# Feed-forward with 4-bit blocks: rounding constants from ScalarE, the addition on VectorE, h one round behind

## What was changed

For both x and h, the seventh step of the scales (the constant as a product on VectorE) goes. ScalarE computes Relu(MAGIC * e - MAGIC) from the masked exponent e, which is the constant less its smallest value; for x a second ScalarE pass adds MAGIC. VectorE adds: for x constant and value, for h constant, MAGIC and value in one instruction. GpSimd only subtracts; for h it subtracts the constant without MAGIC, and VectorE takes MAGIC away in the instruction that multiplies by the scales. The Relu and the addition of h of round r-1, and GpSimd's subtraction, stand in body r, the Relu first in ScalarE's list.

```diff
 x_round on GpSimd
-nc.gpsimd.tensor_tensor(xn[:], xn[:], magic[:], ALU.add).then_inc(pool_x, 1)
-pool.wait_ge(pool_x, 2 * r + 1)
 nc.gpsimd.tensor_tensor(xn[:], xn[:], magic[:], ALU.subtract).then_inc(pool_x, 1)
...
 h_round on GpSimd
-nc.gpsimd.tensor_tensor(xn[:], xn[:], magic[:], ALU.add).then_inc(pool_h, 1)
-pool.wait_ge(pool_h, r + 1)
 nc.gpsimd.tensor_tensor(xn[:], xn[:], magic[:], ALU.subtract).then_inc(h_q, 1)
...
 body of GpSimd
+if exists(r - 1):
+    h_round(r - 1, 1 - par)
 if exists(r + 2):
     x_round(r + 2)
 if exists(r - 2):
     inverse_deviation(r - 2)
-if exists(r):
-    h_round(r, par)
...
 ScalarE
+def x_magic(r):
+    act.wait_ge(x_chain, 7 * r + 6)
+    magic = qx["magic"][0]
+    nc.scalar.activation(magic[:], magic[:], ACT.Relu, scale=MAGIC, bias=magic_col[:, 1:2]).then_inc(x_magic_ok, 1)
+    act.wait_ge(x_magic_ok, 2 * r + 1)
+    nc.scalar.activation(magic[:], magic[:], ACT.Identity, bias=magic_col[:, 0:1]).then_inc(x_magic_ok, 1)
+
+def h_magic(r, par):
+    act.wait_ge(h_chain, 7 * r + 6)
+    magic = qh["magic"][par]
+    nc.scalar.activation(magic[:], magic[:], ACT.Relu, scale=MAGIC, bias=magic_col[:, 1:2]).then_inc(h_magic_ok, 1)
...
 body of ScalarE
+if exists(r - 1):
+    h_magic(r - 1, 1 - par)
 if exists(r):
     gates(r, (2, 3))
+if exists(r + 2):
+    x_magic(r + 2)
 if exists(r - 1):
     h_turned_out(r - 1)
 if exists(r + 1):
...
 VectorE
+def x_add(r):
+    dve.wait_ge(x_magic_ok, 2 * r + 2)
+    xn, magic = qx["xn"][0], qx["magic"][0]
+    nc.vector.tensor_tensor(xn[:], xn[:], magic[:], ALU.add).then_inc(x_chain, 1)
+
+def h_add(r, par):
+    dve.wait_ge(h_magic_ok, r + 1)
+    xn, magic = qh["xn"][par], qh["magic"][par]
+    nc.vector.scalar_tensor_tensor(xn[:], magic[:], MAGIC, xn[:], ALU.add, ALU.add).then_inc(h_chain, 1)
...
 h_scale on VectorE
-nc.vector.tensor_tensor(h_hat[:].rearrange("p t (b k) -> p (t b) k", k=BK), qh["xn"][par][:].rearrange("p (b k) -> p b k", k=BK),
-                        per_block(qh["scale"][par], HB_), ALU.mult).then_inc(h_hat_ok, 1)
+nc.vector.scalar_tensor_tensor(h_hat[:].rearrange("p t (b k) -> p (t b) k", k=BK), qh["xn"][par][:].rearrange("p (b k) -> p b k", k=BK),
+                               MAGIC, per_block(qh["scale"][par], HB_), ALU.subtract, ALU.mult).then_inc(h_hat_ok, 1)
...
 body of VectorE
+for t in range(QT):
+    if exists(r):
+        product(r, t)
+    if t == 1 and exists(r - 1):
+        h_add(r - 1, 1 - par)
+    if exists(r + 2):
+        x_measure(r + 2, (range(0, 2), range(2, 4), range(4, 6), ())[t])
 if exists(r):
-    for t in range(QT):
-        product(r, t)
-        if exists(r + 2):
-            x_measure(r + 2, (range(0, 2), range(2, 5), range(5, 7), ())[t])
     h_measure(r, par, range(0, 1))
 if exists(r - 1):
     h_scale(r - 1, 1 - par)
+if exists(r + 2):
+    x_add(r + 2)
 if exists(r - 2):
     statistics(r - 2)
 if exists(r):
-    h_measure(r, par, range(1, 7))
+    h_measure(r, par, range(1, 6))
```

More of the change, by code:

```diff
@@ L1581 @@
 HALF_ULP_DOWN = 1.0 - 2.0 ** -23
+MAGIC = 0.75 * 2.0 ** 23
 def quantizer_buffers(sb, name, blocks, buffers=1):
@@ L1617, in fp4_scales @@
         if step == 6:
-            v.tensor_scalar(magic[:], magic[:], 1.0, 0.75 * 2.0 ** 23, ALU.max, ALU.mult).then_inc(done, 1)
+            v.tensor_scalar(magic[:], magic[:], 1.0, MAGIC, ALU.max, ALU.mult).then_inc(done, 1)
 def fp4_ffn(nc, x_all, w_gate, w_up, w_down, out):
@@ L1646, in fp4_ffn @@
         cst = sb("cst_f", [P, 3, QT])
+        magic_col = sb("magic_col", [P, 2])
         ps_g = ps("ps_g", [P, 2, 512])
@@ L1654, in fp4_ffn @@
                  "x_chain", "f_pool_x", "x_hat_ok", "x_turned", "xT_ok", "gate_ps", "up_ps", "silu_ok", "h_ok",
-                 "h_chain", "f_pool_h", "h_q", "h_hat_ok", "h_turned", "hT_ok", "down_ps", "f_chain", "f_var_ok",
+                 "h_chain", "x_magic_ok", "h_magic_ok", "h_q", "h_hat_ok", "h_turned", "hT_ok", "down_ps", "f_chain", "f_var_ok",
                  "f_pool", "f_rstd_ok", "y_f_ok", "limits_ok")
@@ L1658, in fp4_ffn @@
          x_chain, pool_x, x_hat_ok, x_turned, xT_ok, gate_ps, up_ps, silu_ok, h_ok,
-         h_chain, pool_h, h_q, h_hat_ok, h_turned, hT_ok, down_ps, f_chain, var_ok,
+         h_chain, x_magic_ok, h_magic_ok, h_q, h_hat_ok, h_turned, hT_ok, down_ps, f_chain, var_ok,
          pool_f, rstd_ok, y_ok, limits_ok) = (sem(n) for n in names)
@@ L1701, in _ @@
                 nc.gpsimd.memset(cst[:, 2], -1.0).then_inc(consts, 1)
-                pool.wait_ge(consts, 3)
+                nc.gpsimd.memset(magic_col[:, 0:1], MAGIC).then_inc(consts, 1)
+                nc.gpsimd.memset(magic_col[:, 1:2], -MAGIC).then_inc(consts, 1)
+                pool.wait_ge(consts, 5)
                 def x_round(r):
@@ L1709, in x_round @@
                     xn, magic = qx["xn"][0], qx["magic"][0]
-                    nc.gpsimd.tensor_tensor(xn[:], xn[:], magic[:], ALU.add).then_inc(pool_x, 1)
-                    pool.wait_ge(pool_x, 2 * r + 1)
                     nc.gpsimd.tensor_tensor(xn[:], xn[:], magic[:], ALU.subtract).then_inc(pool_x, 1)
-                    pool.wait_ge(pool_x, 2 * r + 2)
+                    pool.wait_ge(pool_x, r + 1)
                     nc.gpsimd.tensor_tensor(x_hat[:].rearrange("p (b k) -> p b k", k=BK), xn[:].rearrange("p (b k) -> p b k", k=BK),
@@ L1748, in _ @@
             def _(act):
+                def x_magic(r):
[8 more added lines that the diff above has]
+                    nc.scalar.activation(magic[:], magic[:], ACT.Relu, scale=MAGIC, bias=magic_col[:, 1:2]).then_inc(h_magic_ok, 1)
+                act.wait_ge(consts, 5)
+                x_magic(0)
                 act.wait_ge(w_turned, 1)
@@ L1755, in _ @@
                 last.then_inc(wT_ok, 1)
+                x_magic(1)
                 def gates(r, tiles):
@@ L1809, in x_measure @@
                                limits, steps=steps)
+                def x_add(r):
[6 more added lines that the diff above has]
+                    nc.vector.scalar_tensor_tensor(xn[:], magic[:], MAGIC, xn[:], ALU.add, ALU.add).then_inc(h_chain, 1)
                 dve.wait_ge(limits_ok, 2)
-                x_measure(0)
+                x_measure(0, range(6))
+                x_add(0)
                 dve.wait_ge(weights_in, 16 * W_LOADS)
@@ L1822, in _ @@
                 dve.wait_ge(w_chain, 10)
-                x_measure(1)
+                x_measure(1, range(6))
+                x_add(1)
                 def product(r, t):
```

## The computation

```python
def fp4_quant_dequant(x):                       # BLOCK = 16
    xb = x.reshape(shape[:-1] + (shape[-1] // BLOCK, BLOCK))
    scale = jnp.maximum(jnp.max(jnp.abs(xb), axis=-1, keepdims=True) / 6.0, 1e-12)
    xn = xb / scale
    idx = jnp.searchsorted(_MID, jnp.abs(xn))
    return (_GRID[idx] * jnp.sign(xn) * scale).reshape(shape)

def fp4_linear(x, w):
    return jnp.einsum('bsk,nk->bsn', fp4_quant_dequant(x), fp4_quant_dequant(w))

gate = fp4_linear(x, w_gate)                    # (I, H) = (352, 128)
y = fp4_linear(x, w_up)
h = jax.nn.silu(gate) * y
return fp4_linear(h, w_down)
...
x = _layernorm(x + _L1_ffn_ref(x, ...), axis=-1)
```

## Baseline

| | |
|---|---|
| time, median of 3 runs | 2702.81 us (2702.79 to 2704.84) |
| time of the profiled execution | 2700.57 us |
| its span | 2698.9 us |
| VectorE busy, whole span | 2042.9 us (76%) |
| ScalarE busy, whole span | 1831.2 us (68%) |
| GpSimd busy, whole span | 1588.3 us (59%) |
| window 2510.00 to 2528.50 us: VectorE, GpSimd, TensorE, ScalarE busy | 18.02, 13.77, 13.35, 5.08 of 18.50 us |
| granted TensorE clock in that window | 0.78 |

### Profiler output for the unedited kernel

How to read it: one execution, slowest core, us unless ns; L and a number is a source line. 1 busy time by engine, 2 the same in 40 slices (tenths; PEclk the granted TensorE clock), 3 DMA queues, 4 the chain that set the end, 5 groups by cost and what they waited for, 6 DMA issues and landing times. The chain is left out here.

```text
span 2698.9 us, 63486 instructions
## 1 busy us (share of the span) xinstructions
PE 2194.6 (81%) x22909; PEld 1506.5 (56%) x22909; DVE 2042.9 (76%) x4695; ACT 1831.2 (68%) x5049; POOL 1588.3 (59%) x1218
## 2 busy tenths in 40 slices
PE   6999999999999998479516878778788887647776
PEld 4666666666666665379504555555555555325554
DVE  5777777777777775246654888889888889779995
ACT  5888888888888885046307888899889898512232
POOL 3444444444444441363444888888888889747775
PEclk9999999999999998589858999999989999767878
DMA  3000000000000002233237888898988889400000
GB/s 88 16 15 14 14 14 14 16 14 14 16 15 14 14 12 93 76 93 90 69 93 149 173 171 166 162 173 165 174 161 171 169 159 174 90 9 12 16 16 20
DMA packets 308707, 211.63 MB, mean 78 GB/s; under 512 B 89505, under 2 KB 303042, under 8 KB 308418
## 3 DMA queue, kind: packets, MB, share of 16 engines
q1 hardware_dynamic: 304322, 199.45, 35.8%
q0 software_dynamic: 4096, 8.40, 1.0%
HBM read 171.58 MB, written 36.18 MB: 77 GB/s over the span
## 5 line engine op out<-in xcount | busy, mean ns | idle before, releaser
L1203 POOL TENSOR_TENSOR hs<-hs,c_rep 128x1024 f32<-128x1024 f32 x256 | 601.8, 2367 | 106.4 <-DVE hs L1398 106.1
L1398 DVE TENSOR_TENSOR_SCAN hs<-decay,ps_bx 128x1024 f32<-128x1024 f32 x256 | 580.8, 2275 | 49.7 <-PE ps_bx L1519 35.7
L284 ACT ACTIVATE probs<-neg_s,neg_max 128x256 f32<-128x256 f32 x1024 | 511.6, 502 | 63.0 <-DVE neg_max L366 62.6
L1326 ACT ACTIVATE decay<-rep,a_sb 128x255 f32<-128x255 f32 x1024 | 431.7, 498 | 108.3 <-DMA rep<-d_dram 102.1
L366 DVE CUSTOM_DVE_ANT_0 neg_s<-clipped,ps_rel 128x256 f32<-128x256 f32 x1024 | 369.0, 417 | 172.7 <-DVE clipped L355 143.8
L1519 PE MATMUL ps_bx<-ident_s,w_bx 128*128 128x128 f32 x2048 | 293.3, 290 | 177.4 <-ACT w_bx L1315 118.8
L292 ACT COPY probsT<-ps_T 128x512 f32<-128x512 f32 x512 | 294.8, 576 | 144.1 <-PE ps_T L490 144.1
L1519 PEld LDWEIGHTS ps_bx<-ident_s,w_bx 128*128 128x128 f32 x2048 | 248.9, 149 | 227.9 <-ACT w_bx L1315 134.0
L355 DVE TENSOR_SCALAR clipped<-ps_qk 128x1024 f32<-128x1024 f32 x256 | 312.1, 1219 | 70.8 <-PE ps_qk L466 65.0
L466 PE MATMUL ps_qk<-kT,q_blk 64*128 64x256 f32 x2048 | 292.3, 404 | 3.3 <-POOL q_blk L193 1.8
L477 PE MATMUL ps_rel<-rel_sb,q_rel 64*32 64x256 f32 x8192 | 281.0, 382 | 6.3 <-POOL q_rel L205 6.0
(11 more groups left out here) (247 smaller groups left out, 3914.6 us busy)
## 6 DMA issues: line engine op xcount, KB each, us to landing
rep<-d_dram SPq DMA_DIRECT2D x512, 256.0 KB, 7.8
q_c<-q_dram SPq DMA_DIRECT2D x512, 8.0 KB
d_dram<-delta SPq DMA_DIRECT2D x32, 256.0 KB, 4.7
rows_by_expert<-zero_rows SPq DMA_DIRECT2D x20, 256.0 KB, 4.0
rows<-rows_by_expert SPq DMA_DIRECT2D x20, 256.0 KB, 2.9
outputs_by_expert<-y_st SPq DMA_DIRECT2D x20, 256.0 KB
w_all<-in_moe_packed_w SPq DMA_DIRECT2D x1, 4624.0 KB, 14.6
x_st<-in_attn_x SPq DMA_DIRECT2D x32, 128.0 KB, 2.1
```

What stands on the lines that cost most here:

```text
L284: last = nc.scalar.activation(probs[:, u % 2, n], neg_s[:, u % 2, n], ACT.Exp, scale=-1.0, bias=neg_max[:, u % 2, n:n + 1], accum_out=row_ ...
L1203: nc.gpsimd.tensor_tensor(hs[:, g % HB], hs[:, g % HB], c_rep[:, q % 3].unsqueeze(1).to_broadcast([P, CT, L]), ALU.mult).then_inc(prod_ok, 1)
L1326: last = nc.scalar.activation(decay[:, g % 4, j, 1:], rep[:, h, 4 * j + ks, 1:], ACT.Exp, scale=a_sb[:, 2, at:at + 1])
L1398: nc.vector.tensor_tensor_scan(hs[:, g % HB].rearrange("p j t -> p (j t)"), decay[:, g % 4].rearrange("p j t -> p (j t)"), ps_bx[:, g % 2] ...
```

## Expected

ScalarE's order was taken to bound the feed-forward rounds at 20.9 us, 2.4 more than now: thirteen rounds 31 us, two without x about 3 us each, the end giving 1 to 3 back; 2736 us forecast, 2711 to 2753.

## On the chip

New time over old: 1.0086, so slower.

The changed kernel took 2727.77 us (median of 4 runs, 2725.22 to 2732.11), the kernel before 2703.82 us beside it: ratio 1.0086, 95% interval 1.0067 to 1.0106, so 24 us slower. In the profiled executions the stage ahead of the feed-forward ends at 2361.4 us before and at 2368.8 us after, with nothing changed in it. From there to the end of the span the kernel before takes 337.5 us (to 2698.9) and the changed one 361.4 us (to 2730.2): 23.9 us, as much as the medians differ by. The 7.4 us by which the earlier stages differ in these two executions are no part of the change.

The account below looks back on a forecast made before the run.

Parts of the forecast that it names:

- The main cause: Feed-forward rounds: the h Relu stands behind the copy to x_hatT in ScalarE's order, making a round 2.4 us longer; slower 0.80.
- The length of the loop: Feed-forward round, from the end of one h_hat to the next, through ScalarE's order: 20.9 us, 2.4 more than now.
- The Relu over 1408 columns: ScalarE's Relu of h in the loop: 1.3 us, estimated from 0.59 us for 512 columns.
- the rest to the end of h_hat: Steps from the released product to the next h_hat's end: 6.12 us less 0.43 and 0.55, so 5.15.
- The handovers: Handovers in the loop of one feed-forward round: 0.3 us in all.
- VectorE's own list: Feed-forward round if VectorE alone sets it: 18.9 us, with about 1.0 us of work gained and 0.6 us relief.
- The added work: VectorE per round: loses the constants, gains the additions for h and x, about 1.0 us more work.
- The relief from GpSimd's holds: VectorE per round: one GpSimd h pass goes, the other still holds the 128x32 product, x passes meet h scale; 0.6 us.
- The total: Whole kernel: thirteen rounds give 31 us, two without x about 3 us each, the end 1 to 3 back; 2736 us.
- The last three intervals: End of the feed-forward stage: two rounds without x, about 3 us longer each.
- The other side: VectorE's small products free, TensorE keeps its clock, so the Relu is early: 17.9 us per round, 2693 us; faster 0.13.

## Review

### Why the prediction was right, and which of its terms were off

**The main cause, as forecast.** The prediction said that the Relu of h, put first in ScalarE's list of the next round and so behind the normalised output and the copy of the turned x, would make VectorE's h addition wait and stretch the round. That is what slowed the kernel: VectorE stood for about 2.5 us ahead of the addition in a round in the middle of the stage (36.2 us over all 16 rounds), and with the Relu alone moved ahead of these two pieces of ScalarE work the kernel took 2706.16 us, ratio 1.0004 to the kernel before (interval 0.9995 to 1.0014), where the change took 2727.77 us at 1.0086. The wait, 2.49 us in the round looked at, became 0.60 us, and the round 18.94 us instead of 20.59 in the mean of 12, against 18.52 in the kernel before.

**The length of the loop: 20.9 us forecast, 20.53 measured.** The prediction added up one loop from the end of h_hat, VectorE's multiplication of h by its scales, to the end of the next. By terms: from the end of h_hat to the end of the copy of the turned x 9.41 us forecast, 9.12 measured (2523.65 to 2532.77). The Relu over 1408 columns 1.3 us forecast from 0.59 us for a copy of 512, 1.50 measured; in proportion to the columns the copy gives 1.62, so the 1.3 took a fixed part for granted that the row does not separate. The Trainium skill, in "ScalarE: Activation LUTs", section "What ACT_TABLE_LOAD costs", gives about 280 ns + 0.833 ns per element for an activation whose bias is an operand of one value per partition, as the Relu's is; an estimate from it for 1408 columns is 1.45 us, and the trace has 1.50. The addition (1.62 us) and GpSimd's subtraction (3.16 us) came out as forecast; the rest to the end of h_hat was 5.11 us against 5.15. The handovers, put at 0.3 us, came to nearly nothing, since the Relu's record begins 0.15 us ahead of the copy's end. So the Relu was put too short, and the copy and the handovers too long, which cancels in part.

**VectorE's own list: 18.9 us forecast, a mis-sized term.** The prediction put the round at 18.9 us if VectorE's work alone set it: the old 18.54, 1.0 us more work, and 0.6 us less waiting for GpSimd. The added work of 1.0 us was right (additions of 1.63 and 0.68, less constants of 0.89 and 0.43). The relief from GpSimd's holds was put at 0.6 us, because the x passes were expected to hold the small h scale. They hardly do: that scale went from 0.22 to 0.32 us and the h inverse from 0.25 to 0.37. Against that the scale of x went from 1.83 to 0.19 us and h_hat from 2.17 to 1.62, the inverse of x from 2.51 to 2.98, so that the relief is about 1.5 us. The scales, in the kernel before and then in the changed one:

```profile
L1608 DVE SCALAR_TENSOR_TENSOR qx_scale<-qx_amax,limits 128x32 f32<-128x32 f32 x9 | 16.5, 1834 | 0.3
...
L1608 DVE SCALAR_TENSOR_TENSOR qh_scale<-qh_amax,limits 128x88 f32<-128x88 f32 x9 | 2.0, 217 | 0.0
```

```profile
L1609 DVE SCALAR_TENSOR_TENSOR qh_scale<-qh_amax,limits 128x88 f32<-128x88 f32 x8 | 2.6, 319 | 0.0
L1609 DVE SCALAR_TENSOR_TENSOR qx_scale<-qx_amax,limits 128x32 f32<-128x32 f32 x8 | 1.5, 192 | 0.3
```

With the 1.5 us the same sum gives about 18.0 us. VectorE's busy time in a round fell from 18.06 to 17.29 us, and the round grew all the same, since its length was no longer set there. The 18.94 us of the kernel with the Relu moved ahead meet the 18.9 by chance: in it VectorE still waited about 0.5 us a round for the Relu and 0.7 for TensorE's up products.

**The total: 33 us forecast, 24 measured.** The terms as they were written, 31 and 6 us less 1 to 3, add up to 34 to 36 and not to the 33 of the forecast. Thirteen rounds at 2.4 us were to give the 31 us; it is 12 intervals, of 20.59 us against 18.52, and they give 24.8. The last three intervals add 4.2 us (6 forecast). The stretch ahead of the first h_hat is 2.7 us shorter, which the sum had left out, and the end 2.3 us (1 to 3 forecast): 24.8 + 4.2 - 2.7 - 2.3 = 24.0.

**The other side.** The strongest way to a faster kernel was that GpSimd's shorter list would leave VectorE's small products free and TensorE would keep its clock. Of the products only the scale of x came free (0.19 us); the remaining subtraction held the 128x32 product of x's inverse for 2.99 us. The granted clock over a round went from 0.79 to 0.75, but that is not what slowed the kernel: the second gate pair took 0.80 us in the changed kernel, and 1.38 and 0.76 us in two neighbouring rounds of the kernel before that were both 18.5 us long. TensorE was busy for 12.94 us of a round instead of 13.39.

**Which part of the change costs it.** With the x part alone the kernel took 2702.58 us, ratio 0.9988 (0.9979 to 0.9998); with the h part alone 2749.05 us, ratio 1.0162. So the h part slowed the kernel, and the x part takes back some of that: 20.59 us a round with both, 21.85 with the h part alone. It takes GpSimd's x passes off h_hat (2.17 to 1.62 us) and the constant of x (0.43 us) out of VectorE's list; what is left of the 1.26 us was not taken apart, but with the h part alone neighbouring rounds of 21.26 and 22.09 us differ in TensorE's clock over the second gates (0.76 and 1.38 us for a pair).

### What to carry to other kernels

Work moved to an engine with idle time can cost by its place in that engine's list more than by its length: ScalarE was busy for 8.07 of 20.53 us in a round, and the place of a 1.5 us pass on it still cost 1.65 us a round, until it was put ahead of two pieces of work that could wait (in the round shown TensorE's weight load then stood 0.47 us for one of them, and the whole kernel took the time of the kernel before). When a step of a loop over rounds goes from one engine to another, add up the whole loop through the lists of all engines, ahead of counting busy time. And a hold between VectorE and GpSimd was not removed here by moving the instruction that it hit; look for what will stand there next.

### What the runs showed of the hardware

In these traces GpSimd's subtraction of 3.16 us held the next VectorE instruction with two operands in SBUF until its own end: 2.99 us on a 128x32 product that takes 0.19 us free, and with that product moved away 3.44 us on a 128x512 product that takes 0.68. A reduction (0.68 us) and the product with one operand in PSUM (0.51 us) ran unheld beside GpSimd's addition of 3.17 us in the kernel before. The Trainium skill, "SBUF — State Buffer", section "SBUF: two separate sides", says that the shared ports are locked by whichever starts first for its whole instruction and the other blocks; the trace agrees with these numbers. It goes the other way too: GpSimd's power on 128x4 took 1.02 us in the kernel before, and 2.36 us in the changed one, where VectorE's 1408-column product had begun 0.25 us ahead of it.

Half a microsecond won on VectorE was lost again to TensorE's clock: with the inverse of x moved ahead, TensorE stood idle for 6.22 us instead of 6.92 ahead of turning h, and then stayed at 1.2 GHz beyond the point at which the changed kernel had 2.4 GHz; the round was 20.57 us against 20.53. With the Relu moved ahead, rounds of 18.4 and 19.2 us alternated over most of the stage, and the pair looked at differs in the same way (granted 1.00 in the 1.6 us of the second gates of the one, 0.50 in the 1.4 us of those of the other). The idle time ahead of turning h does not tell the two apart: it was 4.83 and 4.86 us in that pair, and with the h part alone 7.92 us ahead of both a round with an early rise and one with a late rise. What sets the moment of the rise was not tried and stays open.
